# A gated-linear-attention and low-rank feed-forward block on Trainium2: the front by halves of 256 tokens, with loads and the own norm shared out anew

**Trace summary.** The page is one execution under the profiler, slowest core; times in us unless marked ns, Lnnn a source line. Parts: engine busy times, 40 slices in busy tenths (PEclk is TensorE's granted clock), DMA queues, the critical chain, the costliest instruction groups (busy, mean ns, idle before and its releaser), DMA issues.

```text
span 77.3 us, 1352 instructions; the slowest of 8 cores (75.1 to 77.3 us)
## 1 busy us (share of the span) xinstructions
PE 69.7 (90%) x480; PEld 58.4 (75%) x480; DVE 48.2 (62%) x121; ACT 42.3 (55%) x99; POOL 28.3 (37%) x52
## 2 busy tenths in 40 slices
PE   4999457977999999999999999999999999999940
PEld 4999334736788888798899898788997987677620
DVE  0060669418979999998170889397996894140460
ACT  5040053599738997899860005998429347548000
POOL 5604158766074039920000000887025306920000
PEclk9999999999999999999999999999999999999999
DMA  0856999999700000000000000000000000000043
GB/s 3 232 141 155 269 307 282 335 354 193 176 11 0 8 0 4 4 4 0 0 8 0 0 0 0 0 0 0 8 0 0 0 0 0 0 8 0 0 144 128
DMA packets 3111, 5.37 MB, mean 69 GB/s; under 512 B 352, under 2 KB 1888, under 8 KB 3104
## 3 DMA queue, kind: packets, MB, share of 16 engines
q1 hardware_dynamic: 2960, 5.11, 23.6%
q10 hardware_dynamic: 144, 0.17, 0.7%
HBM read 4.75 MB, written 0.52 MB: 68 GB/s over the span
## 4 chain that ended last, share of the span: by engine, by line
PE 73%; DVE 6%; ACT 2%; POOL 1%; issue 1%; POOLq 0%
PE bank L739 8%; PE bank L696 5%; PE bank L832 5%; PE bank L917 5%; PE bank L698 5%; PE bank L697 5%; PE bank L872 4%; PE bank L790 4%; PE bank L907 3%; PE bank L842 3%; PE bank L808 3%; PE bank L887 3%; PE bank L925 3%; PE bank L859 2%; PE bank L908 2%; PE bank L850 2%
## 5 line engine op out<-in xcount | busy, mean ns | idle before, releaser
L930 PE MATMUL bank<-zeros 128*128 128x128 f32 x42 | 7.8, 369 | 1.1 <-POOL zeros L246 1.1
L930 PEld LDWEIGHTS bank<-zeros 128*128 128x128 f32 x42 | 7.6, 282 | 1.1 <-POOL zeros L246 1.1
L363 ACT ACTIVATE sq<-bank 128x128 f32<-128x128 f32 x16 | 4.2, 292 | 7.5 <-PE bank L842 7.4
L307 POOL TENSOR_TENSOR meansq<-ssq,eps_sum 128x4 f32<-128x4 f32 x4 | 0.8, 202 | 15.5 <-ACT sq L363 15.5
L474 DVE BATCH_NORM_STATS2 stats_pre<-x_pre 128x6 f32<-128x256 f32 x4 | 1.7, 419 | 7.1 <-DMA x_pre<-x_pre_dram 7.1
L619 DVE SCALAR_TENSOR_TENSOR gate<-bank,rrms,gate 128x128 f32<-128x128 f32 x16 | 4.5, 345 | 1.9 <-POOL rrms L309 1.3
L597 DVE COPY_PREDICATED probs<-causal,bank 128x512 f32<-128x512 uint32 x4 | 2.7, 734 | 4.5 <-PE bank L832 2.5
L907 PE MATMUL bank<-lowT_own,v_hi 128*128 128x256 f32 x16 | 4.2, 298 | 0.0
L309 POOL TENSOR_TENSOR rrms<-meansq,neg_half 128x4 f32<-128x4 f32 x4 | 4.0, 1008 | 0.3
L872 PE MATMUL bank<-wo,wg 128*128 128x256 f32 x16 | 4.1, 380 | 0.0
L832 PE MATMUL bank<-vals,probs 128*128 128x128 f32 x32 | 4.1, 281 | 0.0
(11 more groups left out here) (177 smaller groups left out, 208.5 us busy)
## 6 DMA issues: line engine op xcount, KB each, us to landing
x_pre<-x_pre_dram SPq DMA_DIRECT2D x4, 128.0 KB, 3.6
x_own<-x_own_dram SPq DMA_DIRECT2D x2, 256.0 KB, 7.3
wv<-wv_dram SPq DMA_DIRECT2D x1, 512.0 KB, 8.8
wg<-wg_dram SPq DMA_DIRECT2D x1, 512.0 KB, 10.6
wo<-wo_dram SPq DMA_DIRECT2D x1, 512.0 KB, 10.3
v<-v_dram SPq DMA_DIRECT2D x1, 512.0 KB, 12.4
out<-x_pre SPq DMA_DIRECT2D x4, 128.0 KB, 1.9
wk<-wk_dram SPq DMA_DIRECT2D x1, 256.0 KB, 6.8
```

The costliest lines, as they stand in the source:

```text
L363: s = act.activation(sq[:, hh, e], banks[SCORE_BANK[pair][hh]][:, e], ACT.Square, accum_out=ssq[:, j, 2 * m + hh:2 * m + hh + 1])
L930: mm(banks[WARM_BANK][:, 0:P], zeros[:, :], zeros[:, :], start=True, stop=True)
```

**Timings so far.**

- median of 3 runs: 78.81 us (78.36 to 79.96)
- profiled execution, its own time: 79.08 us
- its span (slowest core, 3): 77.3 us; cores 75.1 (core 2) to 77.3
- TensorE busy: 69.7 us (90%)
- VectorE, ScalarE, GpSimd busy: 48.2, 42.3, 28.3 us
- granted TensorE clock: 1.00 on six cores, 0.994 on cores 4 and 6
- VectorE, core 3: statistics of two own tiles, their aggregation: 0.74, 0.30 us
- VectorE, core 3: low part of 256 transposed tokens: 0.60 us in the chain of waits

**Reference program.**

```python
x = x + attention(layernorm(x)); x = x + ffn(layernorm(x))
# attention: 4 heads, dk 64, dv 128, chunks of 64 in the reference
q, k, v = x @ Wq, x @ Wk, x @ Wv
gk = log_sigmoid(x @ gk_w1 @ gk_w2 + gk_b2) / 16      # rank 16
b = cumsum(gk within a chunk)
o = (q exp(b) scale) @ H + causal((q exp(b) scale)(k exp(-b))^T) @ v
H = exp(b_last) H + (k exp(b_last - b))^T @ v
o = (o / rms(o) * g_norm_w) * silu(x @ Wg); return o @ Wo
# ffn: rank 64, 1024 wide
return gelu_tanh(x @ U1 @ V1 + b1) @ U2 @ V2 + b2
```

**Modification.** The second prefix tile goes from SyncE's queue to ScalarE's, where `small` is now loaded in two pieces, w1 ahead of that tile and the rest behind it; the first two own tiles are asked for ahead of wk. The prefix is normalized by pairs of tiles, without waiting for the other pair's moments. The high part of the gate's first product (both token groups) and of the own key projection run by halves of 256 tokens. Own tiles 0 and 1 are normalized on ScalarE, 2 and 3 on VectorE; VectorE makes wk's low part, GpSimd did. Twenty warm-up products become thirteen, and nine (one before) stand between the steps of the front. The rest changes the order in the queues of the three engines.

```diff
--- before.py
+++ after.py
@@ -143,12 +143,12 @@
 
 
         x_in = [[sem(f"x_in_{g}{h}") for h in range(n)] for g, n in zip(BOTH, (2, 4))]
-        loads = ("small", "wk", "wq", "wv", "wg", "wo", "u1", "v1", "b1", "u2", "v2", "b2")
+        loads = ("w1", "small", "wk", "wq", "wv", "wg", "wo", "u1", "v1", "b1", "u2", "v2", "b2")
         in_of = {n: sem(f"in_{n}") for n in loads}
         hi_of, lo_of = {n: sem(f"hi_{n}") for n in split}, {n: sem(f"lo_{n}") for n in split}
         w1_hi, w1_lo, w2_hi, w2_lo = map(sem, ("w1_hi", "w1_lo", "w2_hi", "w2_lo"))
         wo_scaled, wo_hi, wo_lo, bias_hi, bias_lo, ones_done = map(sem, ("wo_scaled", "wo_hi", "wo_lo", "bias_hi", "bias_lo", "ones_done"))
-        xn_hi, xn_lo, shift_done = sem("xn_hi"), sem("xn_lo"), sem("shift_done")
+        xn_hi, xn_lo, xn_rest, shift_done = sem("xn_hi"), sem("xn_lo"), sem("xn_rest"), sem("shift_done")
         consts, filled, zeros_done, probs_zero = map(sem, ("consts", "filled", "zeros_done", "probs_zero"))
         stats_done, mv_done, var_done, rstd_done, xn_done, xT_ps, xT_hi, xT_lo = (
             [sem(f"{n}_{g}") for g in BOTH]
@@ -213,18 +213,19 @@
 
         @block.sync
         def _(sp):
-            def load_tokens(g, src):
+            def load_tokens(g, src, hs):
                 n = NT // len(x_in[g])
-                for h, arrived in enumerate(x_in[g]):
+                for h in hs:
                     js = slice(h * n, (h + 1) * n)
-                    sp.dma_start(x[g][:, js, :], src[:, js, :]).then_inc(arrived, 16)
+                    sp.dma_start(x[g][:, js, :], src[:, js, :]).then_inc(x_in[g][h], 16)
 
             def load(name, dst, src):
                 sp.dma_start(dst, src).then_inc(in_of[name], 16)
 
-            load_tokens(PRE, x_pre)
+            load_tokens(PRE, x_pre, (0, 2, 3))
+            load_tokens(OWN, x_own, (0,))
             load("wk", raw["wk"][:, :, :], wk_d)
-            load_tokens(OWN, x_own)
+            load_tokens(OWN, x_own, (1,))
             load("wq", raw["wq"][:, :, :], wq_d)
             load("wv", raw["wv"][:, :, :], wv_d)
             load("wg", raw["wg"][:, :, :], wg_d)
@@ -287,8 +288,7 @@
             pool.wait_ge(w2_lo, GROUPS // 2)
             norm_rstd(OWN, (0, 1))
             norm_rstd(OWN, (2, 3))
-            pool.wait_ge(shift_done, 2)
-            weight_lo("wk")
+            pool.wait_ge(xn_rest, 2)
             weight_lo("wq")
             pool.wait_ge(after_done, MC)
             weight_lo("wv")
@@ -321,11 +321,13 @@
         @block.scalar
         def _(act):
             act.preload_act_table_set("softplus")
-            act.dma_start(pack[:, :], small).then_inc(in_of["small"], 16)
-
-            def take_xT(g):
-
-                for i in range(len(XT_BANKS[g])):
+            act.dma_start(pack[:, W1_AT:W2_AT], small[:, W1_AT:W2_AT]).then_inc(in_of["w1"], 16)
+            act.dma_start(x[PRE][:, 1, :], x_pre[:, 1, :]).then_inc(x_in[PRE][1], 16)
+            act.dma_start(pack[:, W2_AT:], small[:, W2_AT:]).then_inc(in_of["small"], 16)
+
+            def take_xT(g, bs):
+
+                for i in bs:
                     act.wait_ge(xT_ps[g], i + 1)
                     normed, t = normed_T(g, i)
                     act.activation(xT_p[g][0][:, :, t], normed, ACT.Copy).then_inc(xT_hi[g], 1)
@@ -388,22 +390,24 @@
                 act.wait_ge(in_of[name], 16)
                 act.activation(flat(split[name][0][:, :, :]), flat(raw[name][:, :, :]), ACT.Copy).then_inc(hi_of[name], 1)
 
+            act.wait_ge(in_of["w1"], 16)
+            act.activation(w1_split[:, :, :, :], w1, ACT.Copy).then_inc(w1_hi, 1)
+            take_xT(PRE, (0,))
             act.wait_ge(in_of["small"], 16)
-            act.activation(w1_split[:, :, :, :], w1, ACT.Copy).then_inc(w1_hi, 1)
             act.activation(w2_split[:, :], w2, ACT.Copy).then_inc(w2_hi, 1)
             act.activation(neg_bias[:, :], gate_bias, ACT.Copy, scale=-1.0).then_inc(neg_done, 1)
+            take_xT(PRE, (1,))
+            weight_hi("wk")
+            norm((0, 1))
+            take_low(PRE)
             act.activation(norm_scale[:, :], norm_w, ACT.Copy, scale=float(dv) ** 0.5).then_inc(norm_scaled, 1)
-            weight_hi("wk")
-            take_xT(PRE)
-            norm((0, 1))
-            norm((2, 3))
-            take_low(PRE)
+            take_xT(OWN, (0,))
             weight_hi("wq")
-            take_xT(OWN)
+            take_xT(OWN, (1,))
             act.wait_ge(neg_done, 1)
             soft_gates(PRE)
+            take_low(OWN)
             weight_hi("wv")
-            take_low(OWN)
             soft_gates(OWN)
             act.preload_act_table_set("exp_and_others")
             act.wait_ge(after_zero, 1)
@@ -412,14 +416,14 @@
                 act.activation(e_after[:, m, :], after[:, m, 0:T], ACT.Exp, scale=-1.0 / GATE_NORM).then_inc(e_after_done, 1)
             act.wait_ge(after_zero, 2)
             for m in range(MC):
+                take_values(m)
                 act.wait_ge(cum_done, 2 * NT * (m + 1))
                 act.activation(enb[:, m, :, :], cum[:, m, :, :], ACT.Exp, scale=1.0 / GATE_NORM).then_inc(enb_done, 1)
-                take_values(m)
                 act.activation(eb[:, m, :, :], cum[:, m, :, :], ACT.Exp, scale=-1.0 / GATE_NORM).then_inc(eb_done, 1)
+            take_values(2)
             for b in range(2):
                 act.wait_ge(kh_tok_ps, b + 1)
                 act.activation(flat(kh_tok[0][:, 2 * b:2 * b + 2, :]), banks[KH_TOK_BANK[b]][:, :], ACT.Copy).then_inc(kh_tok_hi, 1)
-            take_values(2)
             take_values(3)
             act.preload_act_table_set("silu_and_others")
             weight_hi("v1")
@@ -483,11 +487,11 @@
                 dve.scalar_tensor_tensor(out=shift[:, at], in0=mv[OWN][:, at, 0], scalar=-1.0, in1=rstd[OWN][:, at],
                                          op0=ALU.mult, op1=ALU.mult).then_inc(shift_done, 1)
 
-            def norm(g, js, n):
+            def norm(g, js, n, done):
                 dve.wait_ge(rstd_done[g], n)
                 for j in js:
                     dve.tensor_scalar(xn[g][:, j, :], x[g][:, j, :], mv[g][:, j, 0:1], rstd[g][:, j:j + 1],
-                                      ALU.subtract, ALU.mult).then_inc(xn_done[g], 1)
+                                      ALU.subtract, ALU.mult).then_inc(done, 1)
 
             def rest_xT(g, bs):
 
@@ -516,23 +520,25 @@
                     dve.tensor_tensor_scan(cum[:, m, j, MID - 1::-1], ones, g[:, MID - 1::-1], 0.0, ALU.mult, ALU.subtract).then_inc(cum_done, 1)
 
             norm_moments(PRE, (0, 1))
-            norm_moments(PRE, (2, 3))
-            norm(PRE, (0, 1), 1)
             dve.wait_ge(w1_hi, 1)
             dve.tensor_tensor(w1_split[:, :, :, R:], w1[:, :, :, R:], w1_split[:, :, :, R:].bitcast(F32), ALU.subtract).then_inc(w1_lo, 1)
-            norm(PRE, (2, 3), 2)
-            rest_xT(PRE, (0,))
+            norm(PRE, (0, 1), 1, xn_done[PRE])
+            norm_moments(PRE, (2, 3))
+            norm(PRE, (2, 3), 2, xn_done[PRE])
             norm_moments(OWN, (0, 1))
-            rest_xT(PRE, (1,))
+            rest_xT(PRE, (0, 1))
+            norm_shift((0, 1), 1)
             norm_moments(OWN, (2, 3))
-            norm_shift((0, 1), 1)
-            norm_shift((2, 3), 2)
+            dve.wait_ge(hi_of["wk"], 1)
+            dve.tensor_tensor(flat(split["wk"][1][:, :, :]), flat(raw["wk"][:, :, :]), flat(split["wk"][0][:, :, :]).bitcast(F32),
+                              ALU.subtract).then_inc(lo_of["wk"], 1)
             low_rest(PRE)
+            norm(OWN, (2, 3), 2, xn_rest)
             rest_xT(OWN, (0, 1))
             dve.wait_ge(consts, 1)
-            for m in range(MC):
-                scan_after(m)
+            scan_after(0)
             low_rest(OWN)
+            scan_after(1)
             dve.tensor_copy(flat(xn_split[0][:, :, :]), flat(xn[PRE][:, :, :])).then_inc(xn_hi, 1)
             weight_hi("wg")
             for m in range(MC):
@@ -560,8 +566,8 @@
                 dve.scalar_tensor_tensor(out=by_tile(qg, m), in0=by_tile_bank(Q_BANK[m]), scalar=SCALE, in1=eb[:, m, :, 1:],
                                          op0=ALU.mult, op1=ALU.mult).then_inc(qg_done, 1)
 
-            def keys_rest():
-                for b in range(2):
+            def keys_rest(bs):
+                for b in bs:
                     dve.wait_ge(kh_tok_hi, b + 1)
                     js = slice(2 * b, 2 * b + 2)
                     dve.tensor_tensor(flat(kh_tok[1][:, js, :]), banks[KH_TOK_BANK[b]][:, :], flat(kh_tok[0][:, js, :]).bitcast(F32),
@@ -652,9 +658,9 @@
                 dve.wait_ge(x2b_done, j + 1)
                 dve.tensor_tensor(res[:, j, :], banks[FF_BANK[j]][:, 0:D], x2b[:, j, :], ALU.add).then_inc(res_done, 1)
 
-            for m in range(MC):
-                decayed(m)
-            keys_rest()
+            decayed(0)
+            keys_rest((0, 1))
+            decayed(1)
             hidden_bias()
             hidden_lo()
```

(82 more changed lines are left out.)

**Predicted.** It took arrival and normalization of tokens as the bound, TensorE from 18 us. Gate product and wk's low part together 1.8 us, with the tile guess 2.8, less 0.5 for the clock: 2.3 us, so 76.5 us, range 75.0 to 78.6.

**Effect.** New time over old: 1.019, so slower.

The changed kernel took 80.2 us (median of 4 runs, 79.88 to 81.04), the kernel before 78.73 in the same runs; the ratio is 1.019, with a 95% interval of 1.012 to 1.025. The forecast was 76.5 us. When the same two kernels were run again, in twelve runs of the changed one, the medians were 79.45 and 78.77 us and the ratio 1.005 (1.000 to 1.009). So by the two intervals the change costs between nothing and 2.5%; both ratios lie inside the 2% bound, and neither batch shows the gain. Executions with one die disturbed, or over 1.5% above the fastest of their kernel, are left out of the ratios, but not of the medians.

The account below looks back on a forecast made before the run.

Parts of the forecast that it names:

- The front bounds the time, and shifts of it reach the end: Arrival and normalization of tokens, not TensorE, bound the front; TensorE is full from 18 us, so shortening the front reaches the end.
- The normalized prefix comes at 11.3 us, as before the change, if the last tile lands as before: Front: from the last prefix tile at 8.50 us, the prefix's normalized values come at 11.3 us as now.
- the forecast path: Front, from last prefix tile at 8.50 us: normalized values 11.3, own norm about 13.6, prefix gate product near 17.1.
- The second tile on the other queue may let the last one land 1 us sooner: Token loads: the second prefix tile on the other queue may land the last one 1 us sooner; called a guess.
- The gate product 0.85 us sooner: End of the front: the prefix gate product starts near 17.1 us instead of 17.95, 0.85 us sooner.
- the two savings: Own norm on ScalarE: starts about 13.6 us instead of 14.31, and its 2.29 us halve as VectorE takes tiles 2 and 3.
- TensorE stays full behind it, so that the 0.9 us of wk's low part are gained: Behind the prefix gate product: TensorE stays full, and wk's low part, 0.9 us in the stream, is already done.
- 0.5 us for the clock: Early TensorE: thirteen warm-up products end near 5 us, it idles until about 7.5, first products may run half rate; costs 0.5 us.
- The rival that gave 79.0, or 80.5 with late tiles: Front gaps keep half rate into several microseconds of dense stretch, costing 2 to 3 us; slower overall was given 0.12.

**Why the prediction was wrong.**

The main cause of the measured outcome is the second prefix tile on ScalarE's queue, together with a front in which nearly everything hangs on that tile. Moving this one tile back to SyncE's queue, with everything else of the change in place, gave 0.994 of the kernel before (0.989 to 0.999), all old loads back gave 0.993; the changed kernel itself took 1.019 and, measured again, 1.005. So the loads turn a gain of 0.5 us into a loss of 0.4 to 1.5 us. The forecast was 76.5 us, 2.3 us faster; even with the old loads only 0.5 of that is there. The front has its part in it: with the tile left on ScalarE's queue, but the moments of all four tiles ahead of the first normalization and twenty warm-up products, it was 0.998 (0.994 to 1.001). How the tile costs time is shown in part: on seven of eight cores of the profiled execution the second tile set the start of everything behind it, but on the slowest core it was the fourth tile, on SyncE's queue in both kernels.

- **The front bounds the time, and shifts of it reach the end.** Right. From the prefix gate product to the end the eight cores need 59.5 us in the mean in both kernels, and the time moved by what happened ahead of it: 0.92 us in the mean, 1.07 us on the slowest core of each profile.

- **The normalized prefix comes at 11.3 us, as before the change, if the last tile lands as before.** This step failed. It followed the last prefix tile only. In the new order the moments of the third and fourth tile stand behind the normalization of the first two, which waits for GpSimd's 1/std, so that two such trips come one after the other. On core 0 the own statistics start 5.20 us after the second tile's moments. With the moments of all four tiles first it is 3.50 us, and in one execution the cores with full clock then ended at 75.1 to 75.4 us. Where the fourth tile is the late one, the forecast path is the right one: its moments start at 9.99 us on the slowest core, 1.49 later than on the slowest core before, and the own statistics 2.39 us behind them.

- **"The second tile on the other queue may let the last one land 1 us sooner."** A guess, and wrong. In the profiled executions the fourth tile landed at 7.61 us in the mean of the cores against 7.03 before, and over all of them at 7.21 (56 cores, second tile on ScalarE's queue) against 6.99 (24 cores, on SyncE's), although it was issued 0.46 us sooner. And the second tile, which mattered, came later: its moments started at 5.66 us in the mean and 6.86 on the worst core, against 5.25 at most before and 5.02 at most with the old loads. It landed 0.34 us behind the third tile in the mean of the 56 cores, though both were issued at the same time, so it had in effect become the third. The Trainium skill ("DMA: Bandwidth & Descriptors", "Issuing engines are not separate DMA queues") says that transfers of all issuing engines run on the same 16 DMA engines and interleave, and that a second issuing engine saves only issue time. The runs agree, and here not even issue time was saved for this tile: it was issued at 1.25 us on ScalarE and at 1.23 on SyncE before.

- **The gate product 0.85 us sooner.** Nearly right where the fourth tile is the late one and the clock holds: the gate product then starts 8.7 us behind that tile's moments (five cores of three executions, of the changed kernel and of two variants of it) instead of 9.45. The working does not give this number, though; the two savings that it names, 0.7 us ahead of the own norm and 1.15 in it, would make 1.85. And where the second tile sets the pace nothing of it shows: from the own statistics to the gate product it is 6.35 us at full clock, 6.14 before. With the old loads the gate product came at 16.54 us in the mean against 16.89, so 0.35 us sooner. The normalization of the last two own tiles on VectorE stands behind the prefix's low part (on core 0 at 17.26 us), and the gate product waits for their transposes.

- **TensorE stays full behind it, so that the 0.9 us of wk's low part are gained.** This step failed too, and with the old loads it is the largest part of what is missing. VectorE's second scan was put behind the own low part, GpSimd began wv's low part behind that scan, and TensorE waited about 0.55 us for it on every core. From the prefix gate product to the value projection only 0.11 us were gained (8.31 to 8.20). With both scans first that wait vanished and another, 0.30 us for the own low part, took its place; 0.15 us were left. What takes the rest of the 0.9 us is open.

- **0.5 us for the clock.** Right in its cause and place, and near in size in the profiled execution. The clock fell in waits behind the thirteen warm-up products, which ended at 5.8 to 7.0 us (the forecast had about 5), and not in the dense stretch: from 18 us to 75 it was full on all cores. Products of zeros meant to bridge a short wait took 2.30 instead of 1.28 us. It happened on six of eight cores, on five in waits of 2.0 to 2.9 us ahead of the first transposes, on the slowest one in a wait of 3.26 us ahead of the second pair. From the own statistics to the gate product these cores needed 0.25 to 0.5 us more than the other two (6.59 to 6.83 against 6.35). Two cores with nearly the same landing show it best: second tile's moments at 5.60 and 5.59 us, gate product at 17.62 with the clock fallen and, in the other execution, at 17.13 with it kept. That the worst cores were 2 us behind in span is mostly their later tile. The price can be larger: with the moments of all four tiles first that stretch took 8.16 to 8.23 us against 6.62 to 6.95. There twenty products instead of thirteen took the median from 80.18 to 78.42 us, but the scatter of the first of these numbers (77.91 to 81.67) leaves the size open. In the changed kernel twenty products gave 1.011 (1.004 to 1.019), which does not tell how much of the loss is the clock's.

- **The rival that gave 79.0, or 80.5 with late tiles.** Its number came close to the 80.2 us, by luck: it had the dense stretch run at half speed for several microseconds, and there the clock was full.

- **The slowest core counts.** The sum was made for one core, the slowest of one execution, and for its landings. In the executions that the changed kernel's two ratios rest on, the cores with full clock (0.99 or more) ended at 76.15 and 76.27 us in the mean, hardly later than those of the kernel before, 76.01. The cores with fallen clock, 11 of 24 and 10 of 48, ended at 77.7 and 77.3, against 76.5 for such cores before (78 of 368), and in seven of the nine executions one of them was the slowest of all. With the second tile back on SyncE's queue, alone or with all the old loads, only 3 of 112 cores had a fallen clock, although there too the warm-up had thirteen products. So a late tile and a fallen clock go together, and their shares can't be told apart by these counts.

What stays open: why the change cost more in one batch (1.019) than in the other (1.005), whether the new loads also delay the fourth tile (7.21 against 6.99 us, where single cores range from 5.4 to 10.0), and how much of the loss in the changed kernel is the fallen clock. With the new loads alone the kernel before took 1.013 (1.007 to 1.019), but there wk, which comes later behind the own half, held up ScalarE as well, so that this number is not the tile's alone.

**What to carry to other kernels.**

When a front is cut into halves, write down for each engine what the second half now stands behind: here VectorE's moments of the second half waited behind a round trip through another engine that they didn't need. Then ask it for each tile that may come last. The split order needs 5.20 us from the second tile to the own statistics and 2.39 from the fourth; with all moments first it is 3.50 and 2.51, but the transposes then wait for the fourth tile. Don't put the one transfer that everything waits for on a second queue with other traffic ahead of and behind it, and judge landings by the worst of the cores, not by their mean. Before warm-up products are taken away, look on every core at how long TensorE then waits for its first real work.

**What the runs showed of the hardware.**

The length of TensorE's gap alone did not tell whether the granted clock fell. In one execution of the changed kernel a core that had waited 2.00 us ahead of its first transposes went on at 0.5, in another a core that had waited 2.23 us kept 0.996 over its whole span. With the new loads in the kernel before, a core fell from 1.00 to 0.51 at 11 us after three short waits, none longer than 0.77 us.

The spread of landings was wider than expected. Between the cores of one execution, all of which issue the same loads at the same time, the first use of the second tile started anywhere from 4.30 to 6.86 us.

A cast on VectorE took four times as long beside a subtraction on GpSimd. The cast that makes wg's high part takes 0.68 us in the kernel before and 2.89 in the changed one, while GpSimd makes wv's low part (24.32 to 27.08 us):

```profile
24.16 0.67 DVE L542 CAST xn_pre_hi<-xn_pre 128x1024 fp32r<-128x1024 f32 x1
24.74 2.89 DVE L473 CAST wg_hi<-wg 128x1024 fp32r<-128x1024 f32 x1
27.55 0.28 DVE L519 TENSOR_TENSOR_SCAN cum<-one,soft 128x64 f32<-128x64 f32 x1
```

It ends 0.55 us after GpSimd's instruction, less than the 0.68 that it takes alone, as if it had only then begun, and the cast ahead of it, which started before GpSimd's instruction, took its usual 0.67. The Trainium skill ("SBUF — State Buffer", "SBUF: two separate sides") calls the port pair of VectorE and GpSimd an exclusive lock held for a whole instruction by the one that starts first; that fits these rows. No run here separates what this wait costs in the time. In the kernel before it fell on the cast of the prefix (1.9 us), beside the same subtraction.
